# Causal attention by pairs of heads, with the maxima in a shared ring of three PSUM banks

## The edit

Two heads of one image are worked together. A piece is now 128 keys by two query tiles of both heads (512 columns, or 256 where only the later query tile sees those keys); a pair takes 20 slots where two heads took 24, in four quarters of 2, 4, 6 and 8 pieces, with the pieces of a quarter in a mixed order. The maxima come in 20 units per pair, 12 slots ahead; a unit is one matmul and reduction, or two where both heads fit one bank. They no longer have a bank of their own: they and the side uses share banks 3, 6 and 7 in turn. The masked scores of the maxima are written back to PSUM. Side uses, the steps of routing and the scatters get new slots. The queries are kept in a ring of five quarters, and the exponentials' full-precision buffers are four and not five. Columns streamed for scores, maxima and attended sums are the same in total.

```diff
-            PIECES = [(half, kt, max(kt - NH1 * half, 0) * P, HALF - max(kt - NH1 * half, 0) * P)
-                      for half in range(2) for kt in range(NH1 * (half + 1))]
-
-            PEAKS = [(i, k0, min((i + 1) * P - k0, HALF), (i + 1) * P <= k0 + HALF)
-                     for i in range(NC) for k0 in range(0, (i + 1) * P, HALF)]
+            NQ = NC // 2
+            PAIRS = NH // 2
+            ORDER = ((0, 1), (0, 2, 1, 3), (0, 4, 1, 2, 5, 3), (0, 6, 1, 2, 3, 7, 4, 5))
+            PIECES = [(quarter, kt, HALF // 2 if kt == 2 * quarter + 1 else HALF) for quarter in range(NQ) for kt in ORDER[quarter]]
             NP = len(PIECES)
-            assert NP == 12 and len(PEAKS) == NP
-            NG_ = B * NH
+            FIRST_PIECE = [[x_[0] for x_ in PIECES].index(quarter) for quarter in range(NQ)] + [NP]
+
+            UNITS = []
+            for i in range(NC):
+                for k0 in range(0, (i + 1) * P, HALF):
+                    n = min((i + 1) * P - k0, HALF)
+                    both_heads = [(i, hh, k0, n, (i + 1) * P <= k0 + HALF, hh * n if 2 * n <= HALF else 0) for hh in range(2)]
+                    UNITS += [both_heads] if 2 * n <= HALF else [both_heads[0:1], both_heads[1:2]]
+            assert NP == 20 and len(UNITS) == NP
+            LAST_UNIT = [max(m_ for m_, u_ in enumerate(UNITS) if u_[0][0] // 2 == quarter) for quarter in range(NQ)]
+            NG_ = B * PAIRS
             LAG = 3
+            LEAD = 12
...
-            qT = sb2("qT", [P, 2, 2, L], F32R)
-            pf = sb2("pf", [P, RP, HALF])
...
+            qT = sb2("qT", [P, RQ, 2, HALF], F32R)
+            pf = sb2("pf", [P, RF, HALF])
...
-            T0, T1 = -2 * NP, (NG_ + NH + 1) * NP
+            T0, T1 = -NP, (NG_ + PAIRS + 1) * NP
...
+            QUERY_AT = {5: 0, 7: 1, 11: 2, 17: 3}
+            OUT_AT = {8: (0, 0), 10: (0, 1), 12: (1, 0), 14: (1, 1), 16: (2, 0), 18: (2, 1)}
+            OUT_LATE = {4: (3, 0), 6: (3, 1)}
+            COPY_AT = {5: 0, 9: 1, 15: 2}
+            COPY_LATE = 3
+            TOKENS_AT = {9: 0, 13: 1}
+            WEIGHTS_AT = {1: 0, 3: 1, 15: 2}
+            INPUTS_AT = {5: 0, 11: 1, 15: 2, 17: 3}
...
             def side_uses(T):
                 g, p = of(T)
+                if is_pair((T + LEAD) // NP):
+                    yield "peaks", *of(T + LEAD)
+                b = image_after(g, PAIRS - 1)
+                if b is not None and p in TOKENS_AT:
+                    yield "tokens", b, TOKENS_AT[p]
+                if p in QUERY_AT and is_pair(g + 1):
+                    yield "queries", g + 1, QUERY_AT[p]
+                if p in OUT_LATE and is_pair(g - 1):
+                    yield "out", g - 1, *OUT_LATE[p]
+                if p in OUT_AT and is_pair(g):
+                    yield "out", g, *OUT_AT[p]
+                b, place_ = routed_image(g)
                 if b is not None:
+                    if place_ == 1 and p in (9, 13):
+                        yield "rows", b, p // 13
+                    if place_ == 1 and p == 15:
                         yield "route", b
+                    if place_ == 2 and p == 9:
                         yield "rank", b
+                if is_pair(g) and g % PAIRS == PAIRS - 1 and p in WEIGHTS_AT:
+                    yield "weights", g // PAIRS, WEIGHTS_AT[p]
 
             SIDE = {}
             for T in range(T0, T1):
                 for what in side_uses(T):
+                    SIDE[what] = bank[(3, 6, 7)[len(SIDE) % 3]]
...
+                            for j in range(4):
+                                col = 4 * quarter + j
+                                sp.dma_start(qT[0:1, q_buffer(g, quarter), 0, j * P:(j + 1) * P].bitcast(F32),
+                                             nmax[:, g % 2, col:col + 1].bitcast(F32)).then_inc(row_set[quarter], 16)
...
+                    SCATTER_AT = [(3, p) for p in (0, 2, 5, 7, 9, 12, 14, 16, 18)] + [(4, p) for p in (1, 3, 5, 7, 9, 11, 13)]
...
-                    side = [bank[6], bank[7]]
-                    side_free = [None, None]
+                    side = [bank[3], bank[6], bank[7]]
+                    side_free = [None, None, None]
                     uses = [0]
 
                     def side_bank(signal, count):
-                        k = uses[0] % 2
+                        k = uses[0] % 3
...
+                        for hh in range(2):
+                            last = mm3(to[:, :, hh, :], [qk_w[:, h0 + hh, k, :] for k in range(2)],
+                                       [xT[:, b % 2, k, cols].rearrange("p (i q) -> p i q", q=P) for k in range(2)], True, True)
+                        last.then_inc(a["q_filled"], 1)
...
+                        quarter = UNITS[m_][0][0] // 2
+                        to = side_bank(a["peak_found"], g * NP + m_ + 1)
+                        pe.wait_ge(a["q_high"], NQ * g + quarter + 1)
+                        for i, hh, k0, n, diag, col in UNITS[m_]:
+                            q0 = (2 * (i % 2) + hh) * P
+                            last = t.matmul(to[:, col:col + n], qT[:, q_buffer(g, quarter), 0, q0:q0 + P], xT[:, b % 2, 0, k0:k0 + n],
+                                            start=True, stop=True)
...
+                        for i, hh, k0, n, diag, col in UNITS[m_]:
+                            if i < NH1:
+                                to = nmax[:, g % 2, 2 * i + hh:2 * i + hh + 1]
+                            else:
+                                to = peak[:, g % 2, 2 * (i - NH1) + hh, k0 // HALF:k0 // HALF + 1]
+                            if diag:
+                                need2(dve, "peak_found", g * NP + m_)
+                                last = v.tensor_tensor_reduce(out=source[:, col:col + n], in0=source[:, col:col + n],
+                                                              in1=ahead_wide[:, HALF - n:HALF], scale=1.0, scalar=NEG,
+                                                              op0=ALU.add, op1=ALU.max, accum_out=to)
+                            else:
+                                last = v.reduce_max(to, source[:, 0:n], AX)
+                        last.then_inc(a["peak_found"], 1)
...
                     def mask_diag(T):
+                        both_heads = bank[T % RS][:, 0:2 * P].rearrange("p (h q) -> p h q", q=P)
                         dve.wait_ge(a["scores_ready"], T + 1)
-                        v.tensor_tensor(bank[T % RS][:, 0:P], bank[T % RS][:, 0:P], mask_after[:, :], ALU.add).then_inc(a["diag_masked"], 1)
-
-                    def join_peaks(g):
-                        dve.wait_ge(a["peak_found"], (g + 1) * NP)
-                        if g >= 2:
-                            dve.wait_ge(row_set[1], 16 * NH1 * (g - 1))
-                        both = peak[:, g % 2, FIRST_PEAK:NP].rearrange("p (i k) -> p i k", k=2)
-                        v.tensor_tensor(nmax[:, g % 2, NH1:NC], both[:, :, 0], both[:, :, 1], ALU.max).then_inc(a["peak_joined"], 1)
-
-                    def add_output(g, half, pair):
-                        b = g // NH
-                        n = 4 * g + 2 * half + pair
-                        source = SIDE["out", g, half, pair][:, 0:2 * (P + 1)].rearrange("p (j c) -> p j c", c=P + 1)
+                        v.tensor_tensor(both_heads, both_heads, mask_after[:, :].unsqueeze(1).to_broadcast([P, 2, P]), ALU.add
+                                        ).then_inc(a["diag_masked"], 1)
```

More of the change, by code:

```diff
@@ L1079, in routed_image @@
             def routed_image(g):
-                b = g // NH - 1
-                return (b if 0 <= b < B else None), g % NH
-            row_set = [sem("row_set_low"), sem("row_set_high")]
+                b = g // PAIRS - 1
+                return (b if 0 <= b < B else None), g % PAIRS
+            row_set = [sem("row_set_" + str(quarter)) for quarter in range(NQ)]
             def need2(engine, name, count):
@@ L1090, in of, with is_pair, image_after @@
                 return T // NP, T % NP
-            T0, T1 = -2 * NP, (NG_ + NH + 1) * NP
-            def is_head(g):
+            T0, T1 = -NP, (NG_ + PAIRS + 1) * NP
+            def is_pair(g):
                 return 0 <= g < NG_
-            def image_after(g, h):
-                b = g // NH + 1
-                return b if g % NH == h and 0 <= b < B else None
+            def image_after(g, place_):
+                b = g // PAIRS + 1
+                return b if g % PAIRS == place_ and 0 <= b < B else None
@@ L1102, in is_diag, with quarter_done @@
             def is_diag(T):
-                half, kt, q0, n = PIECES[T % NP]
-                return kt >= NH1 * half
+                quarter, kt, n = PIECES[T % NP]
+                return kt >= 2 * quarter
             def diags_before(T):
                 return NC * (T // NP) + sum(1 for p in range(T % NP) if is_diag(p))
-            def u_count(g, half):
-                return 2 * g + half + 1
+            def quarter_done(g, quarter):
+                return g * NP + FIRST_PIECE[quarter + 1]
```

(130 more changed lines are left out.)

173 lines of the change are left out of this document (69 added, 104 removed).

## The computation

```python
def _L1_attn_ref(x, Wk, Wq, Wv, Wu, bu):        # x = _ln_t(t), (8, 1024, 128)
    h = Wk.shape[0] // e                          # 8 heads, e = 128
    keys    = jnp.einsum('btd,hod->bhto', x, Wk3)
    queries = jnp.einsum('btd,hod->bhto', x, Wq3)
    values  = jnp.einsum('btd,hod->bhto', x, Wv3)
    dot = jnp.einsum('bhqe,bhke->bhqk', queries, keys) / jnp.sqrt(e)
    dot = jnp.where(causal, dot, -jnp.inf)
    attn = jax.nn.softmax(dot, axis=-1)
    out = jnp.einsum('bhqk,bhke->bqhe', attn, values).reshape(b, t, h * e)
    return out @ Wu.T + bu
...
t = t + _L1_attn_ref(_ln_t(t), ...)
t = t + _L1_ffn_ref(_ln_t(t), ...)
```

## Baseline

| | before |
|---|---|
| median of 3 executions | 2489.66 us |
| profiled execution, its own time | 2490.13 us |
| its span | 2488.4 us |
| TensorE matmul busy (x instructions) | 2235.4 us, 90% (x12035) |
| TensorE weight load busy | 1803.0 us, 72% |
| VectorE busy | 1699.6 us, 68% (x4560) |
| GpSimd busy | 1635.1 us, 66% (x1774) |
| ScalarE busy | 1279.2 us, 51% (x2815) |
| DMA | 131.05 MB, mean 53 GB/s |

### One profiled run, no edit

The page is one execution under the profiler, slowest core; times in us unless marked ns, Lnnn a source line. Parts: engine busy times, 40 slices in busy tenths (PEclk is TensorE's granted clock), DMA queues, the critical chain, the costliest instruction groups (busy, mean ns, idle before and its releaser), DMA issues. The chain is left out here.

```text
span 2488.4 us, 41622 instructions
## 1 busy us (share of the span) xinstructions
PE 2235.4 (90%) x12035; PEld 1803.0 (72%) x12035; DVE 1699.6 (68%) x4560; ACT 1279.2 (51%) x2815; POOL 1635.1 (66%) x1774
## 2 busy tenths in 40 slices
PE   4798898899886999999999999999999997499994
PEld 2466666666664888888888888888888886388883
DVE  5787987888745667767767777677777775244444
ACT  3454554554532666666666666666666664133331
POOL 2688878887861666576685776766757766355551
PEclk9887887787876999999999999999999998699996
DMA  2930000000000001010010010100100100355555
GB/s 89 387 128 9 9 9 1 9 1 1 18 5 23 1 2 24 2 30 13 7 36 1 12 31 4 37 4 8 35 2 12 31 4 30 129 194 189 197 180 203
DMA packets 135413, 131.05 MB, mean 53 GB/s; under 512 B 82885, under 2 KB 101359, under 8 KB 135190
## 3 DMA queue, kind: packets, MB, share of 16 engines
q1 hardware_dynamic: 124950, 107.12, 14.1%
q0 software_dynamic: 9088, 17.07, 2.0%
q10 hardware_dynamic: 1152, 4.19, 0.4%
HBM read 64.78 MB, written 65.10 MB: 52 GB/s over the span
## 5 line engine op out<-in xcount | busy, mean ns | idle before, releaser
L1191 POOL TENSOR_TENSOR plo<-pf,phi 128x512 fp32r<-128x512 f32 (+3 forms) x768 | 775.3, 1018 | 414.5 <-ACT phi L1414 385.3
L1412 ACT ACTIVATE pf<-psum 128x512 f32<-128x512 f32 (+3 forms) x768 | 379.3, 494 | 479.1 <-PE psum L1252 339.1
L1414 ACT ACTIVATE phi<-psum 128x512 fp32r<-128x512 f32 (+3 forms) x768 | 377.1, 491 | 0.0
L1301 PE MATMUL psum<-xT,qT 128*128 128x512 f32 (+3 forms) x768 | 286.1, 372 | 43.9 <-DVE nmax L1557 30.2
L1557 DVE CUSTOM_DVE_ANT_0 masked<-psum,ahead_wide 128x128 f32<-128x128 f32 (+3 forms) x512 | 248.2, 485 | 66.9 <-PE psum L1301 60.2
L1250 PE MATMUL psum<-phi,x_tok 128*128 128x512 f32 (+3 forms) x768 | 289.0, 376 | 0.8 <-POOL plo L1191 0.8
L1252 PE MATMUL psum<-qT,xT 128*128 128x512 f32 (+3 forms) x768 | 266.5, 347 | 0.0
L1251 PE MATMUL psum<-qT,xT 128*128 128x512 f32 (+3 forms) x768 | 266.1, 347 | 0.0
L1250 PE MATMUL psum<-qT,xT 128*128 128x512 f32 (+3 forms) x768 | 265.7, 346 | 0.0
L1251 PE MATMUL psum<-plo,x_tok 128*128 128x512 f32 (+3 forms) x768 | 265.0, 345 | 0.0
L1252 PE MATMUL psum<-phi,x_tok 128*128 128x512 f32 (+3 forms) x768 | 265.0, 345 | 0.0
(11 more groups left out here) (288 smaller groups left out, 5324.5 us busy)
## 6 DMA issues: line engine op xcount, KB each, us to landing
wg<-turned_w SPq DMA_DIRECT2D x39, 874.0 KB
routed<-empty SPq DMA_DIRECT2D x1, 34056.0 KB, 95.7
xg<-routed SPq DMA_DIRECT2D x39, 264.0 KB
qT<-nmax SPq DMA_DIRECT2D x512, 0.5 KB
y<-chosen SPq DMA_DIRECT2D x8, 1024.0 KB, 10.3
turned_w<-wT SPq DMA_DIRECT2D x8, 874.0 KB
x_in_sb<-in_x SPq DMA_DIRECT2D x8, 512.0 KB, 3.3
out<-o_st ACTq DMA_DIRECT2D x8, 512.0 KB, 5.2
```

The lines of the kernel that those rows point to most:

```text
L1191: g_.tensor_tensor(plo[:, T % RP, 0:n], pf[:, T % RP, 0:n], phi[:, T % RP, 0:n].bitcast(F32), ALU.subtract).then_inc(a["low_ready"], 1)
L1301: t.matmul(bank[3][:, 0:n], qT[:, g % 2, 0, i * P:(i + 1) * P], xT[:, b % 2, 0, k0:k0 + n], start=True, stop=True).then_inc(a["peak_ready" ...
L1412: s_.activation(pf[:, T % RP, 0:n], bank[T % RS][:, 0:n], ACT.Exp)
L1414: s_.activation(phi[:, T % RP, 0:n], bank[T % RS][:, 0:n], ACT.Exp).then_inc(a["high_ready"], 1)
```

## Measured

Run time went down by 3.9%.

| | before | after |
|---|---|---|
| median | 2487.62 us (2481.24 to 2492.06, 4 runs) | 2388.06 us (2386.38 to 2394.47, 4 runs) |
| ratio | | 0.9606, 95% interval 0.9578 to 0.9635 |
| span of the profiled execution | 2488.4 us | 2384.3 us |

The account below looks back on a forecast made before the run. The prediction took TensorE to bound the attention, its matmuls busy 290 of 300 us. From 2490 us it took 80 for the bank of the maxima and 38 for small matmuls, and added 8 for new waits: 2380 us, range 2325 to 2440.

Parts of the forecast that it names:

- TensorE sets the pace of the attention: Where the change acts, TensorE's matmuls are busy 290 of 300 us at full granted clock, VectorE 217, GpSimd 207, ScalarE 188.
- The bank of the maxima gives 80 us of 107: Weight loads ahead of the maxima idle 107 us over 1306 us; three banks in turn were to gain 80 of it.
- 8 us for new waits: Set against the gain: denser slots bring VectorE nearer its limit, and queries still wait there for ScalarE; 8 us.
- Small matmuls give 38 us: Twelve 128-column matmuls per head become halves of 256-column ones, saving 0.05 us each over 64 heads, 38 us.
- The rest lies off the path: Fewer instructions of ScalarE, GpSimd and VectorE lie off TensorE's path; its columns stay the same, so nothing else leaves it.
- The way to end slower: In the ordered ring, maxima wait behind queries or outputs, half a microsecond in each of 640 slots; near 2585 us; slower 0.07.

## Looking back

### Why the prediction was right

The forecast was 2380 us, from a gain of 80 us at the bank of the maxima, 38 us at small matmuls, and 8 us given back. Measured were 2388 us, 98 us gained by the ratio. Idle times below are those of the profiled executions from 1000 to 1900 us; a pair is two heads, 32 pairs in all. The main cause is the one named: in the kernel before, TensorE waited for VectorE to read the single bank of the maxima. The weight loads ahead of the maxima stood idle 75.2 us in 900 before and 27.9 after. With the maxima put back in a bank of their own and nothing else undone, the kernel took 2429.35 us, 41 us more than the changed kernel; with only the ring of three banks put into the kernel before, it took 2436.67 us, 54 us less than before.

- *TensorE sets the pace of the attention.* Right. The attention, from its first maximum to its last output, went from 1321 to 1222 us, 99 of the 104 us between the two profiled executions, and splitting matmuls without more columns made the kernel slower at once.
- *The bank of the maxima gives 80 us of 107.* Right as to the idle time taken away: 3.4 us per pair fell to 1.2, over 32 pairs about 72 us. Too high for the ring by itself, which is worth 41 to 54 us. The rest of the fall comes with the pairs: with the maxima in a bank of their own and four pieces per pair split into 384 and 128 columns, the changed kernel waits 2.4 us per pair at the maxima, and at 2466.43 us it is still 24 us faster than before. Whether the 20 units instead of 24 or their new slots do that was not separated.
- *8 us for new waits.* Too low. Ahead of the first weight load of the queries' groups TensorE's loads stood idle 12.9 us in 900 after and 0.4 before, about 17 us over the stages of 1222 and 1321 us. In the kernel before with only the ring put in it is 22.9 us: there the ring gives back more, as queries and outputs stand less spread among the maxima, which no run tests by itself.
- *Small matmuls give 38 us.* Right in kind, the term somewhat large. Four pieces per pair split into 384 and 128 columns, which makes 24 more matmuls and no more columns, cost the changed kernel 28 us (2416.01 us), and 37 us where the maxima also had their own bank. It was priced at 0.05 us for each of 24 matmuls; in fact the first of three in a row costs only its share, and two cost 0.05 more each. The forecast also said that the 128-column matmuls become halves of 256-column ones; counted out, a 384 and a 128 become one of 512, which leaves the price as it is.
- *The rest lies off the path.* This was stated too simply. GpSimd and VectorE have fewer instructions, which gained nothing that a run shows, but where GpSimd's work falls matters: with outputs, scatters and steps of routing bunched in neighbouring slots, the changed kernel took 2461.78 us, 74 us more. Its trace shows VectorE held for up to 5.54 us behind GpSimd's subtractions; for one image TensorE stood 8.7 us more and lost 5.4 us at the lower clock. This isn't part of the gain over before, where the same operation took at most 0.46 us from 1000 to 1900 us; it is a loss that the spread slots mostly avoid, with one hold of 2.2 us per image left.
- *The way to end slower, queries and outputs blocking the ring for half a microsecond per slot.* It did not come: the idle time ahead of the first load of the queries is about 0.5 us per pair of 20 slots, where that way had as much in every slot. VectorE was busy 238 of 300 us.

So the sum came near in part because its misses lean against each other: bank and small matmuls by themselves make 41 + 28 = 69 us in the changed kernel (or, one after the other from the kernel with both undone, 37 + 41 = 78 us), and the remaining 20 us or more go with the order by pairs. The shorter wait at the maxima, 2.4 us per pair for 3.4, is large enough for them, but no run shows it to be their cause.

### What to carry to other kernels

Where the busiest engine waits for another to empty one bank, sum the idle time ahead of that one group and count it as the ceiling (a little of it is no wait: in the changed kernel the second weight load of the scores, for which nothing is awaited, stands idle 0.03 us each time); a shared ring takes it away, but gives part of it back ahead of whatever comes next in the ring, so keep the other uses apart. Matmuls of 128 columns with a weight load each did not start closer than 0.11 us one behind another; splitting 512 columns into 384 and 128 four times per pair cost 28 us here with the same columns. Before moving work of GpSimd into neighbouring slots, look for the VectorE operations with both operands in SBUF that would meet it, however small they are.

### What the runs showed of the hardware

- A VectorE operation of 4 elements per partition, both operands in SBUF, took 5.54 us while GpSimd ran four subtractions of two SBUF operands back to back; in its median it takes 0.16. It was not let in between them. The Trainium skill, "SBUF — State Buffer", section "Who interferes with whom", says that a DVE instruction with two SBUF inputs contends with a GpSimd instruction that reads SBUF, and that the one that comes second waits until the first is done. The trace agrees as to the pair of operations, but not as to the length: the wait was longer than one of GpSimd's instructions, about 1.2 us each, and ran over all four. Nor does it agree here as to who was first: VectorE's operation had begun 0.54 us before the first subtraction, while GpSimd issued a scatter. (In the changed kernel's holds of 2.2 us it began some 0.4 us after a subtraction had, and ended with the next one.)
- A stall is dearer than its length. After TensorE stood for 3.33 us, the granted clock of the 4 us from 1438 us was 0.50, and 512 columns took 0.57 and 0.43 us where they take 0.23 at full clock. The Trainium skill, "TensorE: Matmul & The Clock Gate", section "What's actually happening", names the same two levels, 1.2 GHz when idle and 2.4 GHz when busy. By that rule the long holds cost clock as well as time, and the trace agrees: the bunched kernel has 0.98 from 1300 to 1600 us, and the kernel before, whose waits at the maxima reach 1.5 us there, has 1.00. Shorter waits can be followed by it too: with the maxima in a bank of their own and pieces split, one wait of 1.67 us, up to 1385.6 us, was followed by a clock of 0.66 over the 5 us from 1386 us, and six like it were not.
- The attention began at the lower clock in the kernel before and in the changed one. It lasted longer where the maxima have a bank of their own: until 795 us in the kernel before and 789 us in the changed kernel with that bank, for 776 us in the changed kernel and 784 us in the kernel before with the ring (one execution each).
- Of three 128-column matmuls in a row behind a larger one, the first started 0.06 us before the second and the others 0.11 us apart, so a small matmul behind a large one costs less than one behind another small one.
